# Linear attention's opening: constants in two pieces, an early table load, four slots of parts, x loaded by segment, stacks in wide transfers

**Trace summary.** The page is one execution under the profiler, slowest core; times in us unless marked ns, Lnnn a source line. Parts: engine busy times, 40 slices in busy tenths (PEclk is TensorE's granted clock), DMA queues, the critical chain, the costliest instruction groups (busy, mean ns, idle before and its releaser), DMA issues.

```text
span 1306.7 us, 21995 instructions
## 1 busy us (share of the span) xinstructions
PE 1189.9 (91%) x8248; PEld 558.3 (43%) x8248; DVE 716.3 (55%) x1421; ACT 907.7 (69%) x1316; POOL 433.5 (33%) x408
## 2 busy tenths in 40 slices
PE   5779989898699799899979999999999999989997
PEld 2445555555456466666621112222222222246665
DVE  2238777777769898778823112323222321276766
ACT  5223344433187787533369999999999999988984
POOL 3335465555045344356661000001000100045552
PEclk9879999999899999999989999999999999999999
DMA  9999999999110000014210111111011000000001
GB/s 269 143 130 158 138 154 157 154 127 135 26 38 1 1 2 1 4 42 136 81 52 25 41 29 41 45 33 33 26 33 33 25 25 26 1 1 18 33 34 49
DMA packets 74167, 81.62 MB, mean 62 GB/s; under 512 B 8252, under 2 KB 62268, under 8 KB 74044
## 3 DMA queue, kind: packets, MB, share of 16 engines
q1 hardware_dynamic: 74056, 80.16, 31.7%
HBM read 54.96 MB, written 25.17 MB: 61 GB/s over the span
## 4 chain that ended last, share of the span: by engine, by line
PE 31%; ACT 19%; issue 17%; POOL 5%; DVE 2%; ACTq 0%; DVEq 0%; POOLq 0%
ACT prob L1777 17%; PE psum L961 7%; POOL prob L1542 4%; PE psum L1276 4%; PE psum L1245 4%; PE psum L981 4%; PE psum L1758 3%; PE psum L1747 2%; PE psum L1719 2%; PE psum L1255 1%; PE psum L614 1%; POOL v_all L1538 1%; DVE x L396 1%; PE psum L968 1%; PE psum L946 0%
## 5 line engine op out<-in xcount | busy, mean ns | idle before, releaser
L1777 ACT ACTIVATE prob<-psum 128x1024 f32<-128x1024 f32 x512 | 472.2, 1224 | 6.4 <-PE psum L1747 3.5
L1758 PE MATMUL psum<-prob,v_all 128*32 128x512 f32 x2048 | 274.1, 607 | 0.0
L1747 PE MATMUL psum<-q_stack,k_stack 51*128 51x512 f16 x1024 | 187.7, 389 | 25.2 <-issue 3.1
L1747 PEld LDWEIGHTS psum<-q_stack,k_stack 51*128 51x128 f16 x1024 | 45.0, 93 | 295.7 <-ACT prob L1777 278.7
L1793 DVE STREAM_TRANSPOSE turned<-psum 128x512 f32<-128x512 f32 x32 | 23.0, 717 | 236.4 <-PE psum L1758 236.4
L961 PE MATMUL psum<-xT,w_first 128*128 128x512 f16 x512 | 121.4, 382 | 9.4 <-ACT gate L1002 5.1
L1171 POOL TENSOR_TENSOR total<-total,square_h 128x512 f32<-128x512 f32 x56 | 82.3, 1470 | 120.6 <-ACT square_h L1022 118.4
L549 PE MATMUL psum<-xT,w_qkvu 128*128 128x512 f32 x192 | 99.1, 645 | 9.4 <-DMA w_qkvu<-in_w_qkvu 9.4
L474 POOL TENSOR_TENSOR tq_diff<-tq_mag,tq_raw 128x512 f32<-128x512 bf16 x8 | 9.3, 1165 | 279.1 <-DVE tq_mag L461 279.1
L729 DVE TENSOR_TENSOR scored<-psum,decay 128x512 f32<-128x512 f32 x128 | 85.4, 681 | 29.2 <-PE psum L578 29.0
L1376 POOL TENSOR_TENSOR hidden<-gate 128x512 f32<-128x512 f32 x64 | 73.3, 1146 | 79.8 <-ACT gate L1297 73.5
(11 more groups left out here) (180 smaller groups left out, 2001.9 us busy)
## 6 DMA issues: line engine op xcount, KB each, us to landing
parts_dram<-parts SPq DMA_DIRECT2D x32, 384.0 KB, 3.8
q_stack<-parts_dram SPq DMA_DIRECT2D x96, 128.0 KB, 7.9
k_stack<-parts_dram SPq DMA_DIRECT2D x96, 128.0 KB, 8.6
parts_dram<-parts SPq DMA_DIRECT2D x32, 256.0 KB, 2.8
q_stack<-parts_dram SPq DMA_DIRECT2D x96, 64.0 KB, 2.1
k_stack<-parts_dram SPq DMA_DIRECT2D x96, 64.0 KB, 2.1
xT<-in_xT SPq DMA_DIRECT2D x8, 512.0 KB, 8.1
x<-in_x SPq DMA_DIRECT2D x4, 1024.0 KB, 12.1
```

Of the source, the lines that this page charges most:

```text
L1747: m = e.matmul(pairs[r][:, h * N:(h + 1) * N], A.k_stack[head_rows(h), s, pair, kb * P:(kb + 1) * P], A.q_stack[head_rows(h), s, pair, th ...
L1758: m = e.matmul(out_bank(n)[j * HP:(j + 1) * HP, :], v_all[:, b * TB + kb, unit * HU + j, :], A.prob[:, n % 3 * 2 + j // 2, j % 2 * N:(j % ...
L1777: e.activation(A.prob[:, buf, :], pairs[k % 3][:, :], ACT.Exp, scale=SCORE_SCALE).then_inc(signals["a_exp"], 1)
```

**Starting point.**

- median of three runs: 1307.25 us (1307.05 to 1307.82)
- profiled execution: 1308.87 us, span 1306.7 us
- TensorE (PE) busy: 1189.9 us, 91% of the span
- ScalarE (ACT) busy: 907.7 us, 69%
- VectorE (DVE) busy: 716.3 us, 55%
- GpSimd (POOL) busy: 433.5 us, 33%
- mean granted clock of TensorE: 0.973
- one load of x (1 MB), issue to landing, median of four: 12.1 us

**Computes.**

```python
qkvu = x @ W_qkvu.T                                  # q, k, v, u
q, k = silu(q), silu(k)
# blocks of a sequence, decay by a rate s per head
out_block = (q * exp(-s * i)) @ kv + ((q @ k.T) * exp(-s * (i - j)) * (i >= j)) @ v
kv = exp(-s * BLOCK) * kv + (k * exp(-s * (BLOCK - j))).T @ v
o = out * rsqrt(mean(out ** 2) + 1e-6)
x = layernorm(x + (u * o) @ W_out.T)
...                                                  # ternary FFN, softmax attention, ternary FFN
```

**Modification.** The table of constants is put in a new order and loaded in two pieces: first the lags, the causal mask, the steps, the group matrix and the tail (513 of 1153 columns), and behind the q and k weights the rest. TensorE no longer waits for the constants before its first matmul. ScalarE runs one Exp on a spare tile before it waits for the constants, which loads the table. VectorE fills `v_pad` with zeros after the three small slope operations. `L.parts` has four slots. The parts go to DRAM in another layout, by segment, block, part, row of a head, head and token, with one transfer per part, the k parts in reversed order; a half's stacks come back in three transfers for q and three for k, of 48, 32 and 16 partitions. A sequence's x is loaded behind the stacks of a segment. GpSimd decays q one step later in the order. Left out below are the counts of the waits, which follow from these.

```diff
@@ -27,8 +27,8 @@
 HB = P // HD
 PARTS = 3
 
-PAIRS = [(0, 0), (1, 0), (0, 1), (1, 1), (2, 0), (0, 2)]
-KROWS = len(PAIRS) * HD
+ROW_SETS = (3, 2, 1)
+KROWS = sum(ROW_SETS) * HD
 MROWS = PARTS
@@ -50,16 +50,16 @@
 SAFE = 40.0
 NORM_LIMIT = (SAFE / SCORE_SCALE) ** 2
 
-C_ID, C_LAG, C_CAUSAL, C_STEP, C_HEAD, C_GRP, C_ONE = (i * P for i in range(7))
-C_COS = 7 * P
+C_LAG, C_CAUSAL, C_STEP, C_GRP, C_TAIL = (i * P for i in range(5))
+C_REST = C_TAIL + 1
+C_ID, C_HEAD, C_ONE, C_COS = (C_REST + i * P for i in range(4))
 C_SIN = C_COS + TB * HD
-C_TAIL = C_SIN + TB * HD
-C_ALL = C_TAIL + 1
+C_ALL = C_SIN + TB * HD
 
 
 SIGNALS = """
-const_in slopes_in w_qk_in w_vu_in w_out_in xt_in0 xt_in1 x_in0 x_in1 x_in2 x_in3 raw_in w_attn_in out_done
...
@@ -139,8 +139,8 @@
     def projections(s):
         for blk in (0, KB, 1, KB + 1):
             yield [("qk", s, blk)]
-        yield [("u", s, 0), ("decay_q", s)]
-        yield [("u", s, 1)]
+        yield [("u", s, 0)]
+        yield [("u", s, 1), ("decay_q", s)]
         for i in range(GRP):
             yield [("v", s, i)]
         yield [("state", s, i) for i in range(GRP) if (s * GRP + i) % TB != TB - 1]
@@ -255,7 +255,7 @@
         pairs = [whole.enter_context(nc.psum_tensor(f"psum{i}", [P, 2 * N], F32)) for i in range(4)]
         bank = [pairs[i // 2][:, i % 2 * N:(i % 2 + 1) * N] for i in range(8)]
 
-        part_d = [nc.dram_tensor("parts_dram0", [B, 2 * KB, PARTS, P, S], BF16, kind="Internal").ap(),
+        part_d = [nc.dram_tensor("parts_dram0", [SEGS, 2 * KB, PARTS, HD, HB, T], BF16, kind="Internal").ap(),
                   nc.dram_tensor("parts_dram1", [B, 2 * KB, QK_PARTS, P, S], F16, kind="Internal").ap()]
         shift_d = nc.dram_tensor("shifts", [B * NU, MROWS, HU * TB, P], F16, kind="Internal").ap()
 
@@ -283,7 +283,7 @@
             L.qT = sb("qT", [P, 2, KB, T], F32)
             L.kT = sb("kT", [P, KB, T], F32)
             L.rest = sb("rest", [P, 2, T], F32)
-            L.parts = sb("parts", [P, 3, PARTS, T], BF16)
+            L.parts = sb("parts", [P, 4, PARTS, T], BF16)
             L.q_stack = sb("q_stack0", [KROWS, KB, HB, T], BF16)
             L.k_stack = sb("k_stack0", [KROWS, KB, HB, T], BF16)
             L.v_pad = sb("v_pad", [P, 2, GRP, H, HP], F32)
...
@@ -555,6 +555,7 @@
                         m = e.matmul(out[:, 0:D], L.xT[:, s % 2, k, i * P:(i + 1) * P], L.w_qkvu[:, k, 2 * D:3 * D], start=k == 0, stop=k == KB - 1, skip_group_check=True)
                     m.then_inc(signals["v_sum"], 1)
                     out = lin_take(pe, "k_turn", s, i)
+                    pe.wait_ge("const_rest_in", 16)
                     pe.wait_ge("qk_silu", lin.nth("qk", s, KB + 1) + 1)
                     for k in range(KB):
                         m = e.transpose(out[:, k * P:(k + 1) * P], L.kT[:, k, i * P:(i + 1) * P], ident)
@@ -572,7 +573,7 @@
                     s, half, c, par = a
                     n = lin.nth("score", *a)
                     pe.wait_ge("s_decayed", n - 2)
-                    pe.wait_ge(f"lin_stack{half}", 16 * 2 * len(PAIRS) * (s + 1))
+                    pe.wait_ge(f"lin_stack{half}", 16 * 2 * len(ROW_SETS) * (s + 1))
                     for j in range(HU):
                         h = 2 * j + par
                         m = e.matmul(bank[n % 3][:, j * P:(j + 1) * P], L.k_stack[:, half, h, c * P:(c + 1) * P],
@@ -620,6 +621,7 @@
         def linear_act(act):
             e = act.e
             act.wait_ge("eps_set", 3)
+            e.activation(act_spare[:, :], ln_eps[:, :], ACT.Exp)
             act.wait_ge("const_in", 16)
             act.wait_ge("lin_slopes", 2)
             for half in range(KB):
@@ -648,13 +650,13 @@
                     else:
                         act.wait_ge("k_turn", GRP * s)
                     e.activation(out, src, ACT.Silu).then_inc(signals["qk_silu"], 1)
-                    act.wait_ge(f"lin_part{n % 3}", 16 * (n // 3))
+                    act.wait_ge(f"lin_part{n % 4}", PART_OUT * (n // 4))
                     act.wait_ge("qk_silu", n + 1)
-                    e.activation(L.parts[:, n % 3, 0, :], out, ACT.Copy).then_inc(signals["qk_hi"], 1)
+                    e.activation(L.parts[:, n % 4, 0, :], out, ACT.Copy).then_inc(signals["qk_hi"], 1)
                 elif kind == "qk_rest":
                     n = lin.nth("qk_rest", *a)
                     act.wait_ge("qk_rest", n + 1)
-                    e.activation(L.parts[:, n % 3, 1, :], L.rest[:, n % 2, :], ACT.Copy).then_inc(signals["qk_mid"], 1)
+                    e.activation(L.parts[:, n % 4, 1, :], L.rest[:, n % 2, :], ACT.Copy).then_inc(signals["qk_mid"], 1)
                 elif kind == "u":
                     s, half = a
                     act.wait_ge("u_sum", lin.nth("u", s, half) + 1)
@@ -688,13 +690,13 @@
 
         def linear_dve(dve):
             e = dve.e
-            e.memset(L.v_pad[:, :, :, :, :], 0.0).then_inc(signals["zero_v"], 1)
-            dve.wait_ge("const_in", 16)
             dve.wait_ge("slopes_in", 32)
             e.tensor_scalar(L.neg_rows[:, :], L.neg_rows[:, :], -1.0, None, ALU.mult).then_inc(signals["lin_slopes"], 1)
             e.tensor_scalar(L.neg_heads[:, :], L.neg_heads[:, :], -1.0, None, ALU.mult).then_inc(signals["lin_slopes"], 1)
             dve.wait_ge("lin_slopes", 2)
+            dve.wait_ge("const_in", 16)
             e.tensor_scalar(L.k_arg[:, :], L.neg_rows[:, :], const[:, C_TAIL:C_TAIL + 1], None, ALU.mult).then_inc(signals["lin_karg"], 1)
+            e.memset(L.v_pad[:, :, :, :, :], 0.0).then_inc(signals["zero_v"], 1)
             dve.wait_ge("lin_exp", 1)
             e.tensor_tensor(L.decay[:, :, :], L.decay[:, :, :], const[:, C_CAUSAL:C_CAUSAL + P].unsqueeze(1).to_broadcast([P, H, P]),
                             ALU.mult).then_inc(signals["lin_mask"], 1)
...
@@ -783,12 +786,12 @@
                     out = L.qT[:, s % 2, blk, :] if blk < KB else L.kT[:, blk - KB, :]
                     pool.wait_ge("qk_hi", n + 1)
                     pool.wait_ge("qk_lo", n - 1)
-                    e.tensor_tensor(L.rest[:, n % 2, :], out, L.parts[:, n % 3, 0, :], ALU.subtract).then_inc(signals["qk_rest"], 1)
+                    e.tensor_tensor(L.rest[:, n % 2, :], out, L.parts[:, n % 4, 0, :], ALU.subtract).then_inc(signals["qk_rest"], 1)
                 elif kind == "qk_rest":
                     n = lin.nth("qk_rest", *a)
                     pool.wait_ge("qk_mid", n + 1)
-                    pool.wait_ge(f"lin_part{n % 3}", 16 * (n // 3))
-                    e.tensor_tensor(L.parts[:, n % 3, 2, :], L.rest[:, n % 2, :], L.parts[:, n % 3, 1, :], ALU.subtract).then_inc(signals["qk_lo"], 1)
+                    pool.wait_ge(f"lin_part{n % 4}", PART_OUT * (n // 4))
+                    e.tensor_tensor(L.parts[:, n % 4, 2, :], L.rest[:, n % 2, :], L.parts[:, n % 4, 1, :], ALU.subtract).then_inc(signals["qk_lo"], 1)
                 elif kind == "decay_q":
                     s, = a
                     pool.wait_ge("qk_rest", 4 * (s + 1))
@@ -819,25 +822,28 @@
             def load_xT(s):
                 e.dma_start(L.xT[:, s % 2], xT_d[:, s * T:(s + 1) * T].rearrange("(k p) t -> p k t", p=P)).then_inc(signals[f"xt_in{s % 2}"], 16)
 
+            def load_x(b):
+                e.dma_start(x[:, b * TB:(b + 1) * TB, :], x_d[b * S:(b + 1) * S, :].rearrange("(n p) d -> p n d", p=P)).then_inc(signals[f"x_in{b}"], 16)
+
             w_src = w_qkvu_d.rearrange("(k p) n -> p k n", p=P)
             e.dma_start(L.neg_rows[:, :], slope_rows_d).then_inc(signals["slopes_in"], 16)
             e.dma_start(L.neg_heads[:, :], slope_heads_d).then_inc(signals["slopes_in"], 16)
-            e.dma_start(const[:, :], const_d).then_inc(signals["const_in"], 16)
+            e.dma_start(const[:, 0:C_REST], const_d[:, 0:C_REST]).then_inc(signals["const_in"], 16)
             load_xT(0)
             e.dma_start(L.w_qkvu[:, :, 0:2 * D], w_src[:, :, 0:2 * D]).then_inc(signals["w_qk_in"], 16)
+            e.dma_start(const[:, C_REST:], const_d[:, C_REST:]).then_inc(signals["const_rest_in"], 16)
             e.dma_start(L.w_qkvu[:, :, 2 * D:4 * D], w_src[:, :, 2 * D:4 * D]).then_inc(signals["w_vu_in"], 16)
             load_xT(1)
             quant_sp(sp, 0, L.tq, 0)
             e.dma_start(L.w_out[:, :, :], w_out_d.rearrange("(k p) n -> p k n", p=P)).then_inc(signals["w_out_in"], 16)
-            for b in range(B):
-                e.dma_start(x[:, b * TB:(b + 1) * TB, :], x_d[b * S:(b + 1) * S, :].rearrange("(n p) d -> p n d", p=P)).then_inc(signals[f"x_in{b}"], 16)
             for kind, *a in lin.steps:
                 if kind == "qk_rest":
                     s, blk = a
                     n = lin.nth("qk_rest", s, blk)
-                    b, t = divmod(s * T, S)
                     sp.wait_ge("qk_lo", n + 1)
-                    e.dma_start(part_d[0][b, blk, :, :, t:t + T].rearrange("c p t -> p c t"), L.parts[:, n % 3]).then_inc(signals[f"lin_part{n % 3}"], 16)
```

(42 more changed lines are left out.)

**Outcome.** Run time went down by 1.6%.

The changed kernel takes 1286.21 us (median of four runs, 1284.91 to 1288.55) against 1307.15 us before; the ratio is 0.9844, 95% interval 0.9832 to 0.9856. That is 20.9 us less. The total lies 0.8 us from the forecast of 1287 us, but it is made up differently. The traces are of one execution each, 1308.87 us before and 1284.96 us after, so what is read from them adds up to a little more than the difference of the medians. The kernel before ran again beside every experiment, with medians of 1306.77 to 1307.55 us; one of its executions took 1320.06 us at a granted clock of 0.925, which widens the intervals of the ratios of the late decay alone, the early decay put back, x alone and the narrow stacks.

The account below looks back on a forecast made before the run. TensorE was taken to pace the linear attention, the first 357 us, except in its DMA-held opening. Gains of 19 + 2 + 1, less about 2, make 20 us, hence 1287 us, range 1279 to 1297 us.

Parts of the forecast that it names:

- 19 us of TensorE's holes in the first 87 us: Linear attention's opening: fourth slot, later x and wide transfers should remove most of three DMA holes, 19.05 us.
- a fourth hole: TensorE's 2.01 us wait at 64.8 us, of the same DMA kind, should mostly go too.
- constants and table load: Kernel start: two-piece constants and early table load, mostly covered by TensorE's queue of projections, counted as 1 us gained.
- less 2 us: Deduction of about 2 us: three issues per part write, and a first stack perhaps still late.
- VectorE's and GpSimd's order, which stay: Rest of the linear attention stage: paced by TensorE and these engines' unchanged order, so no gain was counted.
- 4.87, 5.92 and 8.26 us of waits: TensorE behind ScalarE at 23.3 us, scores awaiting the first stack, second segment's first stack; most should go.
- 1 to 3 us behind a free TensorE: Opening: the first stack may still land this long after TensorE is free, part of the deduction.
- what was said: Opening: fourth slot, wide transfers and later x together act on all three DMA holes, removing most of 19.05 us.
- x behind the stacks: Opening: x loaded behind the first stacks, one of three measures to remove most of 19.05 us of holes.
- The rival of the forecast: Running stage: x loads of 12.1 us each between stacks, four holding the scores, about 1325 us; slower given 0.04.

Follow-up runs that it names:

- the narrow stacks: Changed kernel with the former DRAM layout of the parts, one write per block and twelve fetches into 16 partitions per half: 1290.05 us, ratio 0.9843.

**Why the total was right and its make-up was not.**

The forecast was 1287 us, faster, in a range of 1279 to 1297 us; the time is 1286.21 us. The sum behind it was 19 us of TensorE's holes in the first 87 us, 2 us of a fourth hole, 1 us for constants and table load, less 2 us, and nothing from the running segments. That sum missed in its largest and in its last term, and the misses happen to cancel: some 11 us came from the opening and 10.5 us from the running segments. That the total came out is luck.

**The main cause of the gain, as measured, is three parts.** Moving GpSimd's decay of q one step later took the kernel, alone, from 1307.55 to 1299.55 us; taken out of the whole change, it cost 6.2 us. On top of the late decay a fourth slot of parts alone gave 1292.49 us and the wide transfers alone 1292.69 us; the whole change, with both, gives 1286.21 us. So the decay's place is worth 6 to 8 us, slots and wide transfers together some 13 us, about 7 us for whichever comes first and 4 to 6.5 us for the other. In the traces slots and wide transfers won, beyond the late decay, 7.8 us up to the second segment's first score (83.42 to 75.62 us) and 4.3 us from there to the FFN (264.1 to 259.8 us).

**The step that failed: "VectorE's and GpSimd's order, which stay".** They didn't stay: two lines of the diff move the decay. Ahead of two operations of the quantization, it held up a chain over four engines; TensorE's wait at the chain's end fell from 10.3 us over the stage to 4.0 us. From the second segment's first score to the FFN the stage became 10.5 us shorter (270.3 to 259.8 us), and in the changed kernel with the decay alone put back it takes 265.9 us: 6.1 of the 10.5 us are the decay's.

The early decay held the chain up in two ways, and no run has one without the other. GpSimd's two operations stood behind it in GpSimd's own order, and VectorE's two bf16 steps beside it took 1.37 and 1.38 us, and 0.42 us each where GpSimd was idle. At the place read late in the stage the chain lost 1.91 us (4.10 to 2.19 us). GpSimd was busy with the decay until 266.52 us and went on at 266.89 us, when VectorE's second step had ended, so the longer steps by themselves account for 0.36 us there and the decay's place in GpSimd's order for the rest. Undisturbed, it takes 3.35 us from the start of VectorE's first step to the end of GpSimd's second operation; over the six such places of the stage before, this was 11.4 us longer in all, and VectorE's longer steps by themselves account for 2.4 us of it. The steps themselves fit turns taken one after the other: GpSimd's two decays end at 265.11 and 266.53 us, VectorE's two steps at 265.39 and 266.81 us, both 0.28 us later, and so do all ten longer steps of the stage before, each behind the GpSimd operation beside it. The Trainium skill, page "SBUF — State Buffer", section "SBUF: two separate sides", has this as a port pair that VectorE and GpSimd share under an exclusive lock held for a whole instruction. The trace agrees: in all ten cases the step waits out GpSimd's operation, by the same 0.28 us, and is not slowed by a share of its speed.

**The holes: right in kind, wrong as a sum.** It was counted that 4.87, 5.92 and 8.26 us of waits would mostly go. They became 1.01, 8.23 and 7.56 us. A TensorE that comes earlier waits longer for stacks that come only somewhat earlier: waits of one chain don't add up. TensorE ran out of other work 8.2 us earlier (37.55 to 29.38 us), while the first stack was asked for only 1.5 us earlier (27.50 to 25.98 us) and the first score came 11.63 us after that instead of 15.97 us. The first stack had been put at 1 to 3 us behind a free TensorE; it was 8.23 us behind. From the first matmul to the second segment's first score TensorE's waits fell from 21.75 us (4.87 + 0.69 + 5.92 + 2.01 + 8.26) to 16.80 us (1.01 + 8.23 + 7.56), and the time in which it did not wait, with the same matmuls, from 77.35 - 21.75 = 55.60 us to 66.51 - 16.80 = 49.71 us. With 0.31 us of an earlier start that makes the 11.15 us won in the opening. The 5.9 us of shorter matmuls were not in the forecast at all. They show at TensorE's clock. Four matmuls of the v products of before, behind the holes:

```profile
29.56 2.07 PE L555 MATMUL psum<-w_qkvu,xT 128*128 128x256 f32 x4 [0.69 <-ACT uT L662]
```

They took 2.07 us at a granted clock of 0.50, the level of 1.2 GHz (29.50 to 31.70 us), behind holes of 4.87 and 0.69 us; the four at 24.00 us in the changed kernel, behind a hole of 1.01 us, took 1.13 us at 1.00, the level of 2.4 GHz. From 40 to 60 us the mean granted clock was 0.83 before and 0.98 after. Holes thus cost twice here, once as a wait and once as slower matmuls behind them.

**The fourth slot and the wide transfers did what was said**, one for ScalarE's copy, the other for the stacks. With three slots in the changed kernel the holes behind ScalarE were 2.06 and 4.42 us again and it took 1290.85 us. In the running segments either one did by itself: on top of the late decay both kernels need some 260 us from the second segment's first score to the FFN, as the whole change does. Stretches in which the first stack was moved, before and then after (length; busy PE, PEld, DVE, ACT, POOL with their instructions; granted clock, DMA share, GB/s; the DMA share adds up the times of the packets that start in the stretch, so it can pass 1):

```profile
29.00:39.00 10.00, 7.98 (x34) 6.58 (x34) 3.40 (x8) 1.93 (x6) 6.00 (x8) 0.71 1.15 119
```

```profile
27.00:34.00 7.00, 2.38 (x20) 2.12 (x18) 2.12 (x5) 0.38 (x1) 4.50 (x7) 1.00 1.03 187
```

With the DMA engines busy throughout in both, the fetches into 16 partitions each ran at 119 GB/s and those into 48, 32 and 16 at 187 GB/s (178 GB/s from their first packet to their last, 26.97 to 36.23 us). The Trainium skill, page "SBUF — State Buffer", section "Door 1: The DMA port swizzle", states 104 GB/s into partitions 0 to 15, 189 GB/s into 0 to 31 and 196 GB/s into 0 to 63, because the first range reaches four ports and the others eight. The trace's 119 and 187 GB/s lie near these figures, but it doesn't show that the ports are the reason: the new layout also made the packets longer, 211 for 1.31 MB in the stretch after against 1309 for 1.19 MB before. Short packets alone don't hold a transfer to 119 GB/s, as the loads of x over 128 partitions, 2077 packets for 2.09 MB, ran at 349 GB/s from 12 to 18 us before. No run changed the partitions or the packets alone.

**x behind the stacks was counted as a gain and is none.** With x back at the start the changed kernel takes 1285.31 us; with x moved alone the kernel before takes 1316.63 us, 9 us more. The rival of the forecast, that loads of x between the stacks would hold up the running stage, was true of the kernel with three slots, narrow stacks and the early decay, though by another path: not the scores' stacks came late, but ScalarE's copy waited for a slot, 2.52 us at one place. In the changed kernel the loads cost nothing that the times show; which of its other parts takes the cost away was not tried part by part.

**Constants and table load**, counted as 1 us: with the old order of the constants, the memset first and no early load the changed kernel takes 1287.26 us, a difference inside the scatter. ScalarE ended its tables earlier and then stood 2.7 us for the first projection, whose operands the queue still brought at 9.11 us.

**What to carry to other kernels.**

Read a diff for what changes its place in an engine's order, not only for what is new: here two lines that move GpSimd's decay of q were worth 6 to 8 of 20.9 us. The trace of before showed both signs of it: GpSimd went on to the operations that a chain over four engines waited for only 0.36 us after the decay, and VectorE's steps beside the decay took three times their usual length. Waits that hang on one another are counted at the last place where they meet, not summed: the first score came 5.9 us earlier, the second segment 11.2 us earlier, and with x loaded at the start of the changed kernel a first score 4.4 us later became a second segment only 1.4 us later. A part that costs alone (x behind the stacks, 9 us) can be harmless with others, so each part is tried both alone and taken out of the whole.

**What was not expected of the hardware.**

VectorE's two-input bf16 steps of 128x512 took 0.42 us alone and up to 1.38 us beside GpSimd's two-input operations, and each of the ten longer ones of the stage before ended 0.28 us after the GpSimd operation beside it. Fetches into 16 partitions held all DMA engines busy (share 1.15) at 119 GB/s, where the loads at the start, from 6 to 18 us of the kernel before and mostly over 128 partitions, ran at 346 GB/s. A busy share near 1.0 did not tell whether the transfers were late: late decay with four slots (share 1.04 from 200 to 240 us) and late decay with wide transfers (0.73) took 260.1 and 260.2 us from the second segment's first score to the FFN.
